# x turned by VectorE from 32x32 blocks, MLP tile 5 of its second layer taken behind the first masks, state update directly behind the sums of its chunk

### Which function is being tuned?

```python
qkv = x @ Wqkv + bqkv                                  # x [16, 512, 256]
xn = q_or_k / norm(q_or_k)                             # for each head
feat = exp(clip((xn @ omega) * sqrt(2 s) - s, -20, 20)) * sqrt(weight) / sqrt(32)
# causal sums, in chunks of 128 tokens with a carried state
kv_cur = cumsum(kf * v) + kv_state ; k_cur = cumsum(kf) + k_state
out = (qf . kv_cur) / max(qf . k_cur, 1e-6)
x = layernorm(x + out @ Wout + bout)
h = [x, -x] @ sign(k0) * s0 ; h = relu(h) * 2          # 512 -> 1024
h = h @ sign(k1) * s1       ; h = relu(h) * 2          # 1024 -> 1024
x = layernorm(x + h @ sign(k2) * s2)                   # 1024 -> 256
```

### What was edited?

x of the sequences 1 to 15 is loaded a second time, in 8 DMAs of 32 partitions each, so that each 32x32 block of x lies where VectorE's 32x32 turn leaves it in the transposed layout: VectorE writes `xT` itself, in two instructions for each sequence. In the looped passes they stand behind the turns of unit vectors 1 and 3, in the first pass behind the first masks. TensorE's turns and ScalarE's copies stay for sequence 0 alone. VectorE takes MLP tile 5 behind the four masks of chunk 0, where it stood before them. In the passes with an MLP, `add_state(c)` stands before `scores(c + 1)`.

```diff
+        x_blocks = sb("x_blocks", [P, KT, TT, 4, 2 * HD])
...
+            def load_blocks(seq):
+                for q in range(4):
+                    for k in range(KT):
+                        at = P * k + 2 * HD * q
+                        sp.dma_start(x_blocks[2 * HD * q:2 * HD * (q + 1), k, :, :, :].rearrange("j t b i -> j (t b) i"),
+                                     x[bass.ds(seq, 1), :, at:at + 2 * HD].rearrange("o (n j) i -> j (o n) i", j=2 * HD)
+                                     ).then_inc(blocks_loaded, 16)
...
-            load(1, 1, KT)
-            with sp.Fori(0, B - 2) as i:
-                load(i + 2, (i + 1) + 1, (i + 1) * KT + KT)
+            load_blocks(1)
+            sp.wait_ge(xt_filled, KT)
+            load(1, 1)
+            sp.wait_ge(x_turned, KT)
+            load_blocks(2)
+            with sp.Fori(0, B - 3) as i:
+                load(i + 2, (i + 1) + 1)
+                sp.wait_ge(x_turned, (i + 1) * KT + KT)
+                load_blocks(i + 3)
                 store(i, i * 2 + 2)
...
@@ scalar, sequence
-                if following is not None:
-                    copy_in(following)
...
@@ vector
+            def turn_in(k, seq):
+                dve.wait_ge(blocks_loaded, seq * 16 * 4 * KT)
+                nc.vector.transpose(xT[:, k, :], x_blocks[:, k, :, :, :].rearrange("p t b i -> p (t b i)")
+                                    ).then_inc(x_turned, 1)
...
@@ vector, sequence
                     turn_unit(1, a, f is None)
+                if f is not None and following is not None:
+                    turn_in(0, following)
                 if f is not None:
                     hidden(0, f)
...
                     turn_unit(3, a, f is None)
+                if f is not None and following is not None:
+                    turn_in(1, following)
                 if f is not None:
                     hidden(1, f)
...
-                    if f is not None:
+                    if f is not None and g < 3:
                         hidden(2 + g, f)
                 if a is not None:
                     for half in range(2):
                         mask(0, half, a)
+                if f is not None:
+                    hidden(5, f)
+                if f is None:
+                    for k in range(KT):
+                        turn_in(k, following)
...
@@ tensor
             def begin(a, which=slice(0, 2)):
-                pe.wait_ge(xt_taken, a * KT + KT)
+                pe.wait_ge(x_turned, a * KT)
...
@@ tensor, sequence
-                if following is not None:
-                    turn_in(following)
                 if f is not None:
                     hidden1(6, f, halves[0])
                 if a is not None:
                     for half in range(2):
                         scores(0, half, a)
-                if following is not None:
-                    pe.wait_ge(xt_taken, following * KT + KT)
...
                             causal_sum(c, 0, a)
                             causal_sum(c, 1, a)
+                            add_state(c, a)
                             scores(c + 1, 0, a)
                             scores(c + 1, 1, a)
-                            add_state(c, a)
```

More of the change, by code:

```diff
@@ L226, in build @@
         xres_ready = sem("xres_ready")
+        blocks_loaded = sem("blocks_loaded")
+        x_turned = sem("x_turned")
         xt_filled = sem("xt_filled")
@@ L326, in _, with load @@
             sp.dma_start(k2_u8, k2.rearrange("(k p) n -> p k n", p=P)).then_inc(k_loaded, 16)
-            def load(seq, kept, turned):
+            def load(seq, kept):
                 src = x_v[bass.ds(seq, 1)].rearrange("o p t c -> p (o t) c")
                 sp.wait_ge(xres_ready, kept)
-                sp.wait_ge(xt_filled, turned)
                 sp.dma_start(x_land[:, :, :], src).then_inc(x_loaded, 16)
+            def load_blocks(seq):
[5 more added lines that the diff above has]
+                                     ).then_inc(blocks_loaded, 16)
             def store(seq, made):
@@ L339, in store @@
                 sp.dma_start(dst, y[:, :, :]).then_inc(stored, 16)
-            load(1, 1, KT)
-            with sp.Fori(0, B - 2) as i:
-                load(i + 2, (i + 1) + 1, (i + 1) * KT + KT)
+            load_blocks(1)
[7 more added lines that the diff above has]
+                load_blocks(i + 3)
                 store(i, i * 2 + 2)
-            for seq in (B - 2, B - 1):
+            load(B - 1, B - 1)
+            for seq in (B - 3, B - 2, B - 1):
                 store(seq, seq * 2 + 2)
@@ L454, in square, with copy_in @@
                 act.activation(sq[:, t % 2, :], qk[:, t, :], ACT.Square).then_inc(sq_ready, 1)
-            def copy_in(a):
+            def copy_in():
                 for k in range(KT):
-                    act.wait_ge(xt_filled, a * KT + k + 1)
+                    act.wait_ge(xt_filled, k + 1)
                     act.activation(xT[:, k, :], spare[k], ACT.Copy).then_inc(xt_taken, 1)
@@ L562, in sequence @@
                             ins.then_inc(y_ready, 1)
-            copy_in(0)
+            copy_in()
             sequence(None, 0, 1)
@@ L803, in layernorm_scales, with sequence @@
                 return stt(scratch, mean, -1.0, scale, ALU.mult, ALU.mult)
-            def sequence(f, a, more, base, total):
+            def sequence(f, a, following, base, total):
+                more = following is not None
                 steps = Steps(dve, v_step, base, total)
@@ L922, in _ @@
             dve.wait_ge(consts_made, CONSTS)
-            sequence(None, 0, True, 0, V_FIRST)
+            sequence(None, 0, 1, 0, V_FIRST)
             with dve.Fori(0, B - 2) as i:
-                sequence(i, i + 1, True, i * V_LOOP + V_FIRST, V_LOOP)
-            sequence(B - 2, B - 1, False, (B - 2) * V_LOOP + V_FIRST, V_LAST)
-            sequence(B - 1, None, False, (B - 2) * V_LOOP + V_FIRST + V_LAST, None)
+                sequence(i, i + 1, i + 2, i * V_LOOP + V_FIRST, V_LOOP)
+            sequence(B - 2, B - 1, None, (B - 2) * V_LOOP + V_FIRST, V_LAST)
+            sequence(B - 1, None, None, (B - 2) * V_LOOP + V_FIRST + V_LAST, None)
         @block.tensor
@@ L944, in f_taken, with turn_in @@
                 pe.wait_ge(f_drained[n % F_RING], 1 + seq * F_TURNS + n // F_RING + 1)
-            def turn_in(a):
-                pe.wait_ge(x_loaded, a * 16 + 16)
+            def turn_in():
+                pe.wait_ge(x_loaded, 16)
                 for k in range(KT):
@@ L1186, in _ @@
             pe.wait_ge(consts_made, 1)
-            turn_in(0)
+            turn_in()
             pe.wait_ge(wqkv_loaded, 16)
-            begin(0)
+            pe.wait_ge(xt_taken, KT)
+            project_in(0, 0)
             sequence(None, 0, 1)
```

### What did one profiled run look like?

How to read it: one execution, slowest core, us unless ns; L and a number is a source line. 1 busy time by engine, 2 the same in 40 slices (tenths; PEclk the granted TensorE clock), 3 DMA queues, 4 the chain that set the end, 5 groups by cost and what they waited for, 6 DMA issues and landing times.

```text
span 1389.8 us, 35699 instructions
## 1 busy us (share of the span) xinstructions
PE 1352.0 (97%) x14208; PEld 885.7 (64%) x14208; DVE 986.7 (71%) x2212; ACT 603.5 (43%) x1043; POOL 280.7 (20%) x526
## 2 busy tenths in 40 slices
PE   5899999999999999999999999999999999999987
PEld 3756758576575766758566575766757566585754
DVE  6877776768667677776767667776776777767763
ACT  2846261453616336262453616436262352615421
POOL 3030130502205040040502305031040501305010
PEclk8899999999999999999999999999999999999999
DMA  4000010100101001010000101001010010100000
GB/s 128 11 16 2 2 32 2 31 3 2 32 2 31 2 1 32 2 32 2 18 15 2 32 3 31 2 2 32 2 32 2 3 31 2 32 2 16 2 16 16
DMA packets 23482, 22.78 MB, mean 16 GB/s; under 512 B 4648, under 2 KB 22952, under 8 KB 23336
## 3 DMA queue, kind: packets, MB, share of 16 engines
q1 hardware_dynamic: 23336, 20.45, 4.9%
HBM read 12.06 MB, written 8.39 MB: 15 GB/s over the span
## 4 chain that ended last, share of the span: by engine, by line
PE 95%; DVE 2%; ACT 2%; issue 0%; DMA 0%; SPq 0%; ACTq 0%; DVEq 0%
PE fring L999 32%; PE ring L957 12%; PE ring L1047 9%; PE fring L1011 8%; PE ring L1028 5%; PE o_ps L1076 5%; PE ring L1104 5%; PE fring L983 4%; PE s_ps L1094 4%; PE ring L1057 3%; PE o_ps L1081 3%; PE o_ps L983 2%; PE s_ps L983 2%; PE fring L967 1%; ACT feat L516 0%; ACT feat L521 0%
## 5 line engine op out<-in xcount | busy, mean ns | idle before, releaser
L999 PE MATMUL fring<-h,w 128*128 128x512 f16 x2048 | 464.9, 379 | 0.0
L999 PEld LDWEIGHTS fring<-h,w 128*128 128x128 f16 x2048 | 194.3, 98 | 225.8
L383 POOL TENSOR_TENSOR rn_t<-rn 128x64 f32<-128x64 f32 x93 | 27.3, 294 | 967.9 <-DVE ssq L690 963.0
L653 DVE SCALAR_TENSOR_TENSOR h<-fring,h 128x512 f16<-128x512 f32 x192 | 131.2, 690 | 121.3 <-ACT h L440 120.3
L440 ACT ACTIVATE h<-fring 128x512 f16<-128x512 f32 x192 | 113.9, 593 | 174.7 <-PE fring L999 154.1
L957 PE MATMUL ring<-wqkv_sb,xT 128*128 128x512 f32 (+1 forms) x512 | 174.9, 492 | 5.5 <-DVE xres L756 2.2
L722 DVE TENSOR_TENSOR probs<-ring,causal 128x512 f32<-128x512 f32 x256 | 159.2, 683 | 25.0 <-PE ring L1047 25.0
L851 DVE TENSOR_SCALAR feat<-ring,cst 128x512 f32<-128x512 f32 x128 | 97.8, 806 | 66.6 <-PE ring L1028 66.6
L957 PEld LDWEIGHTS ring<-wqkv_sb,xT 128*128 128x128 f32 x512 | 94.1, 191 | 77.4 <-issue 70.0
L1047 PE MATMUL ring<-feat 64*128 64x128 f32 x2048 | 132.6, 279 | 1.3 <-DVE feat L860 1.3
L1047 PEld LDWEIGHTS ring<-feat 64*128 64x128 f32 x2048 | 119.6, 188 | 17.7 <-issue 15.6
(11 more groups left out here) (130 smaller groups left out, 1783.6 us busy)
## 6 DMA issues: line engine op xcount, KB each, us to landing
x_land<-in_x SPq DMA_DIRECT2D x16, 512.0 KB, 5.4
out<-y SPq DMA_DIRECT2D x16, 512.0 KB, 3.6
h<-in_k SPq DMA_DIRECT2D x1, 1024.0 KB, 7.3
wqkv_sb<-in_Wqkv SPq DMA_DIRECT2D x1, 768.0 KB, 4.4
h<-in_k SPq DMA_DIRECT2D x1, 512.0 KB, 7.0
bqkv_sb<-in_bqkv SPq DMA_DIRECT2D x1, 384.0 KB, 5.1
om<-in_omega SPq DMA_DIRECT2D x16, 16.0 KB, 2.9
wout_sb<-in_Wout SPq DMA_DIRECT2D x1, 256.0 KB, 2.8
```

The costliest lines, as they stand in the source:

```text
L653: stt(dst, bank, 0.0 if relu else X_SCALE, hi, ALU.max if relu else ALU.mult, ALU.subtract).then_inc(taken, 1)
L999: ins = mm(fring[n % F_RING][:, :], w1[:, k, m * P:(m + 1) * P], h0[:, k, part, :], start=(k + part == 0), stop=(k == HT - 1 and part == 1))
```

### What were the times without the change?

| | before |
|---|---|
| time, median of 3 runs (lowest to highest) | 1391.97 us (1389.92 to 1391.98) |
| profiled execution, its own time | 1391.48 us |
| its span, instructions | 1389.8 us, 35699 |
| mean granted TensorE clock | 0.989 |
| busy: PE / PEld | 1352.0 us (97%) / 885.7 us (64%) |
| busy: DVE / ACT / POOL | 986.7 us (71%) / 603.5 us (43%) / 280.7 us (20%) |
| chain that ended last, by engine | PE 95%, DVE 2%, ACT 2% |
| turns of x on TensorE (L950) | 128 matmuls of 128x128 f32 |
| copies to `xT` on ScalarE (L459) | 32, 0.587 to 0.608 us each |
| turns of 128x512 f32 in SBUF on VectorE (L715) | 64, median 671 ns |
| DMA queue q1 | 23336 packets, 20.45 MB, 4.9% of 16 engines' span |

### What was predicted before the run?

TensorE, busy 97% of the span, was taken as the bound. 12.3 us from the looped passes plus 0.23 us from the last attention pass's wait, summed as 12.5 us, took 1391.5 to 1379.0 us, range 1376.5 to 1384.0.

### Faster or slower?

The edit saved 0.74% of the run time.

| | before | after |
|---|---|---|
| time, median (lowest to highest) | 1391.97 us (1389.92 to 1392.38, 4 runs) | 1381.65 us (1379.35 to 1382.64, 4 runs) |
| ratio to before, 95% interval | | 0.9926 (0.9914 to 0.9939) |
| profiled execution, span | 1389.8 us | 1380.6 us |
| PE matmuls, busy | 14208, 1352.0 us | 14088, 1342.5 us |
| ACT busy / DVE busy | 603.5 / 986.7 us | 588.5 / 999.6 us |

The kernel is 0.74% faster. The 9.2 us between the two spans are the sum of a gain in the looped passes and a loss in the first pass.

The account below looks back on a forecast made before the run.

Parts of the forecast that it names:

- TensorE bounds the loop, so what leaves its program leaves the time: Looped passes: removing eight turns of x saves 0.88 us in each of fourteen, 12.3 us, if no new wait replaces them.
- The first pass put at nothing: First pass: taken as bound by the exchange between engines, so nothing was counted for removing the turns there.
- MLP tile 5 taken behind the first masks keeps a new wait out of the looped passes: VectorE's order: should remove the last attention pass's 0.23 us mask wait and keep it from appearing in the looped passes.
- VectorE's two turns cost nothing: VectorE: two added turns, 0.67 us each, each ahead of an MLP tile before which it idles 1.55 us.
- The second load comes in time: DMA: 4096 more packets of 128 bytes per sequence arrive in time within a pass of some 80 us.
- its estimated price of 12 us of all 16 DMA engines for each sequence: Second load of x: at queue q1's mean of 47 ns a packet, an estimated 12 us spread over 16 engines.
- The state update is worth zero and keeps its margin: Moving the update saves no TensorE work, zero gain; kf copies end 0.56 us before the sums end.
- the strongest way to slower: New order takes the state update's margin: three 0.34 us waits in each of 15 passes, 15 us, ending at 1394 us.

### Why was the prediction right, and where it missed?

**Main cause.** The kernel went from 1391.97 to 1381.65 us because TensorE, which bounds it, no longer turns x in the 14 looped passes. These eight turns occupied 0.88 us in each of them, 12.3 us in all. With eight turns that nobody reads put back in those passes alone, the time was 1394.62 us, 13.0 us above the changed kernel, and in its trace the stretch from the end of the first pass to the last attention pass took 1202.26 us, where it took 1202.13 us before the change and 1189.40 us after it.

**TensorE bounds the loop, so what leaves its program leaves the time: right.** In the trace the stretch from the end of the first pass to the last attention pass shrank by 12.73 us. With eight turns put back in the first pass alone, which leaves the looped passes as they are in the changed kernel, it shrank by 11.39 us, and with the state update alone put back behind the scores by 12.24 us. So the 12.73 us, like any single trace, are good to about a microsecond; the forecast of 12.3 us lies among the three.

**The first pass put at nothing: wrong, by 2.1 us.** The prediction took the first pass as bound by the exchange between engines, so that taking the turns out there would change nothing. This step makes up most of the 2.65 us between the forecast of 1379.0 us and the measured median. The removed turns did stand in time in which TensorE would otherwise have waited, but they kept it busy there. Before, the granted clock rose from 0.50 (1.2 GHz) to 1.00 (2.4 GHz) at 45 us; after, TensorE was idle for 1.12 us at that place and the clock stayed at 0.50 until 53 us. The second row of 16 scores and the two groups behind it, which follow each other without a wait, took 4.82 us instead of 2.69. The pass took 45.67 us from its first projection of features to the next sequence's first projection, instead of 43.56. With eight turns of the identity put back in this pass alone it took 43.56 us again, and the kernel 1379.11 us (1378.94 to 1379.99, against 1379.35 to 1382.64 without them); that kernel still has VectorE's two turns and the second load in the pass, so these are not the cause. The Trainium skill, "TensorE: Matmul & The Clock Gate", in its part on the clock gate, says that "the default state is throttled, and activity releases the throttle"; the trace agrees: the clock stood at 0.50 while gaps of 0.9 to 1.0 us lay between the projections of features, and rose at 45 us where turns filled the next gap, at 53 us where nothing did. Which part the closed gap has in this and which the added matmuls was not separated.

**MLP tile 5 taken behind the first masks keeps a new wait out of the looped passes: right, and worth more than the change shows.** With VectorE taking the tile ahead of the masks again, TensorE waited 0.2 us for the first mask in each of 15 passes, 3.3 us in all, and the time was 1386.66 us, 5.0 us above the changed kernel; the rest of the 5.0 us is open. In the kernel before only the last attention pass, which has no turns of x, had this wait, 0.23 us; with the turns gone and the tile ahead of the masks, each looped pass has it too.

**VectorE's two turns cost nothing: right.** They take 0.67 us each, and VectorE still idles 0.96 us ahead of the next tile, where it idled 1.55 us. With TensorE's turns put back beside them in the looped passes, the stretch from the end of the first pass to the last attention pass took 1202.26 us, where it had taken 1202.13 us without VectorE's turns. The Trainium skill, "VectorE: DVE Perf Modes", in its section on the three transpose paths, says that VectorE turns each 32x32 block by itself and not a 128x128 tile as a whole; the change is built to that, the DMA placing the blocks, and the trace shows the price of a 128x512 tile at 0.67 us, the same as for the unit vectors.

**The second load comes in time: right; its estimated price of 12 us of all 16 DMA engines for each sequence: too high.** Queue q1 took 4.9% of 16 engines' time before and 9.2% after, for 63,360 more packets: 0.043 x 16 x 1381 us over them is 15 ns each, where the mean of the queue before had given 47 ns. The load of a sequence is then 4 us of all 16 engines and not 12. With the turns put back in the first pass alone the share was 8.7%, which gives 13 ns. No wait of an engine for this load is listed.

**The state update is worth zero and keeps its margin: right.** The kf copies ended at 709.36 us and the update began at 709.93. With the update behind the scores again the time was 1382.07 us, that of the changed kernel within the spread of its runs. The prediction named a wait of 0.34 us ahead of the first pass's state update as the strongest way to slower, if it came in each pass. It stayed one wait in that pass, and did not appear in the others.

**A start 1.17 us later: open, and hardly the change's.** The first projection of features begins at 31.56 us instead of 30.39: the weights came 0.62 us later and the 32 matmuls behind them took 12.55 us instead of 11.98. This start lay between 30.68 and 32.87 us, and those 32 matmuls took 12.00 to 13.48 us, in the five traces of the changed kernel and its variants, whose program is the same up to there, so it says little about the change. Within these matmuls TensorE's weight loads stand 0.85 us apart at first and 0.43 us apart later; the closer spacing begins at 10.85 us before and behind 12.31 us after. That looks like the two levels of the clock, but the profile prints a clock of 1.00 throughout, so it is not shown. It stays open whether the kernel before tends to start sooner.

### What carries over to other kernels?

Where one engine is busy for 97% and each of its groups follows the last without a wait, read the price of a piece of its work from the start of one group to the start of the next, multiply by the passes, and move the piece to an engine that idles just there. Then look for what the piece had covered: here a wait for a mask in each pass, which had to be moved too (3.3 us), and in the first pass the activity that brought TensorE's clock up (2.1 us). Here, work on TensorE in a stretch at the lower clock was not free to remove, although the engine would only have waited in its place.

### What did the runs show of the hardware?

Eight 128x128 turns whose result nobody reads, 1.75 us of TensorE from their start to the next group's, most of it at the lower clock, made the first pass 2.11 us shorter than without them: the granted clock rose between 45 and 46 us and not at 53 us. And a DMA of 128-byte rows, 512 packets in each of 8 transfers, cost 13 to 15 ns of an engine for each packet and landed 3.6 us after its issue in the median, which in this kernel nothing waited for.
